# First graph's records summed by bf16 one-hots times three bf16 parts, in place of fp32 matmuls

**Trace summary.** One profiled execution on the slowest core, in us unless ns is written; L12 is line 12 of the kernel. 1 busy time (PEld: TensorE's weight loads), 2 busy tenths in 40 slices (PEclk: granted clock), 3 DMA queues, 4 the chain that ended last, 5 costly groups with the idle time before them and its releaser, 6 DMA issues.

```text
span 6144.2 us, 74550 instructions
## 1 busy us (share of the span) xinstructions
PE 3818.4 (62%) x18406; PEld 2718.0 (44%) x18407; DVE 2687.1 (44%) x8082; ACT 1397.1 (23%) x1920; POOL 4467.5 (73%) x4521
## 2 busy tenths in 40 slices
PE   0000000089899999999950555655578888888870
PEld 0000000089755555555530555555455555555550
DVE  8998000044433333333320555555474444444447
ACT  7874000000022222222210000000033434343430
POOL 2888777777777777777777777777777777777770
PEclk9999999955599999999985777787768888989875
DMA  6123222433200000000001333333502112111126
GB/s 241 32 40 103 53 53 53 91 76 78 45 10 6 6 9 5 6 9 6 5 9 23 104 104 105 105 104 104 103 4 26 30 30 30 30 30 30 30 28 220
DMA packets 516272, 334.11 MB, mean 54 GB/s; under 512 B 389400, under 2 KB 439342, under 8 KB 514254
## 3 DMA queue, kind: packets, MB, share of 16 engines
q0 software_dynamic: 157568, 149.16, 12.1%
q1 hardware_dynamic: 311624, 110.08, 7.4%
q10 hardware_dynamic: 46982, 73.94, 3.8%
HBM read 228.14 MB, written 103.89 MB: 54 GB/s over the span
## 4 chain that ended last, share of the span: by engine, by line
POOL 54%; issue 22%; DMA 9%; PE 7%; DVE 4%; SPq 2%; ACT 1%; POOLq 0%; DVEq 0%; ACTq 0%
POOL rec L738 39%; POOL rD L771 9%; POOL rH L760 6%; PE psum L1762 4%; DMA rH<-xl,mring 3%; DMA rD<-gat,mring 2%; PE psum L1829 2%; DMA rD<-rO 2%; DMA rec<-rD,iring 1%; DVE rX L1421 1%; SPq L565 1%; DMA mring<-rec 1%; PE psum L1865 0%; DVE rD L790 0%; DVE rD L792 0%
## 5 line engine op out<-in xcount | busy, mean ns | idle before, releaser
L738 POOL DMA_INDIRECT rec<-pring,iring x1806 | 1739.1, 963 | 561.6 <-issue 561.6
L771 POOL DMA_INDIRECT rD<-gat,mring x1088 | 1034.5, 951 | 357.1 <-issue 345.1
L738 POOL DMA_INDIRECT rec<-rD,iring x782 | 900.4, 1151 | 339.1 <-issue 231.4
L1762 PE MATMUL psum<-rO,rH 128*128 128x128 f32 x3328 | 601.0, 364 | 666.6 <-DMA rH<-xl,mring 629.3
L760 POOL DMA_INDIRECT rH<-xl,mring x832 | 790.7, 950 | 278.3 <-issue 246.7
L1762 PEld LDWEIGHTS psum<-rO,rH 128*128 128x128 f32 x3328 | 581.4, 276 | 686.4 <-issue 269.5
L1177 DVE TENSOR_TENSOR rB<-rB,psum 128x256 f32 x832 | 350.1, 421 | 485.2 <-PE psum L1762 410.7
L1511 ACT ACTIVATE rH<-psum,bnf 128x512 f32<-128x512 f32 x416 | 323.6, 778 | 873.9 <-PE psum L1679 873.9
L1085 DVE SCALAR_TENSOR_TENSOR rX<-psum,gate,rX 128x256 f32 (+1 forms) x416 | 181.1, 479 | 778.6 <-PE psum L1693 773.8
L1829 PE MATMUL psum<-rB,rS 128*128 x832 | 477.0, 713 | 4.5 <-issue 4.4
L1837 PE MATMUL psum<-rS,rH 128*128 128x256 f32 x1664 | 416.9, 407 | 3.0 <-DVE ham L1287 3.0
(11 more groups left out here) (269 smaller groups left out, 4854.6 us busy)
## 6 DMA issues: line engine op xcount, KB each, us to landing
rec<-pring,iring POOLq DMA_INDIRECT x1806
rec<-rB SPq DMA_DIRECT2D x52, 528.0 KB, 15.1
rS<-rec ACTq DMA_DIRECT2D x104, 264.0 KB, 2.8
rB<-experts_out SPq DMA_DIRECT2D x13, 2048.0 KB, 10.9
rD<-in_edge_attr SPq DMA_DIRECT2D x45, 544.0 KB
rD<-gat,mring POOLq DMA_INDIRECT x1088
rH<-xl,mring POOLq DMA_INDIRECT x832, 2.8
experts_out<-ham ACTq DMA_DIRECT2D x52, 256.0 KB, 2.0
```

Of the source, the lines that this page charges most:

```text
L738: pool.indirect_dma_start(records[n], bass.IndirectOffsetOnAxis(ap=iring[:, s, c:c + 1], axis=0), record, None).then_inc(s_sc[s], 16)
L771: pool.indirect_dma_start(r2[:, s, c * GW:(c + 1) * GW], None, gat_d[:], bass.IndirectOffsetOnAxis(ap=mring[:, s, c * R2:c * R2 + 1], axis ...
L1762: mm = pe.matmul(bank[4 * s + c // 2][:, at:at + P], rows1[:, s * SC + c, k * P:(k + 1) * P], oh[:, s * SC + c, :], start=True, stop=True)
```

**Timings so far.**

| what | value |
|---|---|
| median of 3 runs | 6138.71 us (6136.11 to 6141.01) |
| the profiled execution's own time | 6145.88 us |
| its span | 6144.2 us |
| TensorE (PE) busy | 3818.4 us, 62% |
| TensorE weight loads (PEld) | 2718.0 us, 44% |
| VectorE (DVE) busy | 2687.1 us, 44% |
| ScalarE (ACT) busy | 1397.1 us, 23% |
| GpSimd (POOL) busy | 4467.5 us, 73% |
| chain that ended last, by engine | POOL 54%, issue 22%, DMA 9%, PE 7%, DVE 4% |
| stretch of graph 0's sums | 1250 to 1627 us |

**Computes.**

```python
def _L0_gnn_ref(x, edge_index, edge_attr, u, batch, W1, b1, W2, b2):
    n = x.shape[0]                                   # 6250
    src = edge_index[0]                              # 100000 edges
    sums = jax.ops.segment_sum(edge_attr, src, num_segments=n)          # 64 features, fp32
    counts = jax.ops.segment_sum(jnp.ones((edge_attr.shape[0],), edge_attr.dtype), src, num_segments=n)
    edge_attr_agg = sums / jnp.maximum(counts, 1.0)[:, None]
    u_expanded = u[batch]
    combined = jnp.concatenate([x, edge_attr_agg, u_expanded], axis=1)
    h = jax.nn.relu(combined @ W1 + b1)
    return h @ W2 + b2

x = x + _L0_gnn_ref(_layernorm(x, axis=-1), edge_index, edge_attr_64, ...)
x = x + _L0_ffn_ref(_layernorm(x, axis=-1)[None], ...)[0]
x = x + _L1_gnn_ref(_layernorm(x, axis=-1), ..., edge_weight, src, dst)
x = x + _L1_ffn_ref(_layernorm(x, axis=-1)[None], ..., edge_index)[0]
```

**Modification.** The one-hot of a chunk is made in bf16, for all eight chunks of a half of the ring at once. A feature, in fp32, is taken as three bf16 parts: `record16` is the upper half of the word, `rest1` is the feature minus that part and is again read by its upper half, and `rest2` is what then remains, read by its upper half. The three parts add up to the feature exactly. TensorE multiplies the one-hot with each part, into the same place in PSUM: three bf16 products for each chunk. The number within the bucket and the 1.0 are exact in bf16, so only the first product has 66 columns and the others have 64. VectorE does three wide operations for a half where it did eight one-hots, and TensorE waits once for each half, not once for each chunk.

```diff
--- before.py
+++ after.py
@@ -236,6 +236,8 @@
         rD = Region("rD", 3 * TG * D)
         aring = rD.take(2, SS, A0)
         rD.restart()
+        rest1, rest2 = rD.take(2 * SC, EA), rD.take(2 * SC, EA)
+        rD.restart()
         xln, xT = rD.take(TG, D), rD.take(KD, W)
         rD.restart()
         ohT = rD.take(2 * SC, P, dt=BF16)
@@ -272,6 +274,7 @@
         zero = rO.ap[:, 2 * SC * P - 512:2 * SC * P]
         ident = sb("ident", [P, P])
         identb = sb("identb", [P, P], BF16)
+        iotab = sb("iotab", [P, P], BF16)
         ones = sb("ones", [P, P])
         nch = sb("nch", [64, 3])
         nchi = sb("nchi", [64, 1], I32)
@@ -331,6 +334,11 @@
         zero_l, zero_r = zero[:, 0:P], zero[:]
         acc0f = acc0.rearrange("p t w -> p (t w)")
         zero_l0, zero_r0 = acc0f[:, 0:P], acc0f[:, 0:512]
+
+        def upper(a, w):
+
+            return a.rearrange("p c w -> p (c w)").bitcast(BF16).rearrange("p (c w t) -> p c w t", w=w, t=2)[:, :, :, 1]
+        record16, rest1_16, rest2_16 = upper(oring, A0), upper(rest1, EA), upper(rest2, EA)
 
 
         by_k = lambda a: a.rearrange("(k p) n -> p k n", p=P)
@@ -1028,6 +1036,7 @@
                 v.wait_ge(s_idx[s], 16 * ITERS[0])
             v.memset(X[:, whole_tiles:TPAD, :], 0.0).then_inc(s_pre, 1)
             d.add(v.memset(acc0, 0.0))
+            d.add(v.tensor_copy(iotab[:], iota[:]))
             v.memset(xl3, 0.0).then_inc(s_xl3, 1)
             signal(s_par)
 
@@ -1036,8 +1045,11 @@
                 for s in range(2):
                     v.wait_ge(s_bld[s], i * 16 + 16)
                     v.wait_ge(s_mm[s], i * SC + FREE)
-                    for c in range(SC):
-                        v.tensor_scalar(oh[:, s * SC + c, :], iota[:], oring[:, s * SC + c, EA:EA + 1], None, ALU.is_equal).then_inc(s_oh[s], 1)
+                    part = slice(s * SC, (s + 1) * SC)
+                    v.tensor_tensor(rest1[:, part, :], oring[:, part, 0:EA], record16[:, part, 0:EA], ALU.subtract).then_inc(s_oh[s], 1)
+                    v.tensor_tensor(ohb[:, part, :], iotab[:].unsqueeze(1).broadcast_to([P, SC, P]), record16[:, part, EA:EA + 1].broadcast_to([P, SC, P]), ALU.is_equal).then_inc(s_oh[s], 1)
+                    v.wait_ge(s_oh[s], i * 3 + 2)
+                    v.tensor_tensor(rest2[:, part, :], rest1[:, part, :], rest1_16[:, part, :], ALU.subtract).then_inc(s_oh[s], 1)
             for s in range(2):
                 v.wait_ge(s_mm[s], C0 * SC + FREE)
             own()
@@ -1651,9 +1663,13 @@
                 for s in range(2):
                     _, at = nc.values_load_multi_w_load_instructions(off0[:, bass.ds(i * (2 * SC) + s * SC, SC)], engines=PE_ONLY, min_val=0, max_val=7 * 512 - A0, skip_runtime_bounds_check_because=CLAMPED)
                     pe.wait_ge(s_bld[s], i * 16 + 16)
+                    pe.wait_ge(s_oh[s], i * 3 + 3)
+                    pe.sem_inc(s_ppass, 1)
                     for c in range(SC):
-                        pe.wait_ge(s_oh[s], i * SC + (c + 1))
-                        pe.matmul(sumbank0[:, bass.ds(at[c], A0)], oh[:, s * SC + c, :], oring[:, s * SC + c, :], start=False, stop=False, skip_group_check=True).then_inc(s_mm[s], 1)
+                        n = s * SC + c
+                        pe.matmul(sumbank0[:, bass.ds(at[c], A0)], ohb[:, n, :], record16[:, n, :], start=False, stop=False, skip_group_check=True)
+                        pe.matmul(sumbank0[:, bass.ds(at[c], EA)], ohb[:, n, :], rest1_16[:, n, :], start=False, stop=False, skip_group_check=True)
+                        pe.matmul(sumbank0[:, bass.ds(at[c], EA)], ohb[:, n, :], rest2_16[:, n, :], start=False, stop=False, skip_group_check=True).then_inc(s_mm[s], 1)
 
             def turn(source, banks, j0=0):
```

**Estimate beforehand.** The prediction took GpSimd's one-after-another record scatters to bound the kernel. The sum on the path was 0 us, with a few microseconds possible through GpSimd's pace, giving 6138 us, range 6131 to 6147.

**After the run.** Run time went up by 0.72%.

The changed kernel takes 6182.99 us (median; 6180.26 to 6185.99), the kernel before 6138.8 us in the same comparison: 1.0072 of it, 95% interval 1.0055 to 1.009. It is slower by 44 us. The profiled execution took 6180.26 us, its span is 6178.5 us.

A forecast was written before the change was run, and what follows sets the result against it.

The forecast's parts named there:

- GpSimd bounds the kernel here: Where the change acts, GpSimd, not TensorE, bounds: 1,806 scatters, each 963 ns and about 0.3 us of issue.
- the branch with the first graph's sums: VectorE's last piece there ends at 3183.6 us, GpSimd turns to the gathers at 3346.8 us: some 160 us of slack.
- 2,496 bf16 products: TensorE's added products of 66 or 64 columns in the sums stage, replacing 1,664 fp32 passes: between 107 and 437 us.
- whatever the stage gains or loses: The 376 us sums stage grows by 67 us at worst; gain or loss only alters TensorE's wait, 0 us on the path.
- The upper bound: Highest total claimed for TensorE's added bf16 products in the sums stage: 437 us.
- the nearest row: Profile row used to size TensorE's products: a bf16 product of 20 columns, 175 ns long, 43 ns busy when overlapping.
- VectorE's present work: VectorE's 175 us busy in the sums stage costs GpSimd about 1 us in all; changing it, a few microseconds.

The follow-up runs named there:

- TensorE's part of the change alone: Changed kernel with one-hots by eight narrow bf16 operations, no subtractions, all three products taking the feature's upper half; 6136.37 us against 6135.94 us.

**Why the prediction was wrong.**

The prediction was 6138 us, no change, and the kernel takes 44 us more. The main cause: the change makes the one-hots of eight chunks with one wide comparison that reads two inputs from SBUF, and a GpSimd scatter (an indirect DMA that writes 128 records) that starts during it stands until it is over. There are 104 such comparisons of 1.22 us while GpSimd, which sets the end of the kernel up to there, sends scatters of 0.96 us. In the trace of the changed kernel 50 of some 270 scatters of this stage take 1.7 to 2.0 us, each begun within a comparison; together they lost 46 us. In the kernel before, with this comparison added and nothing else done with it, the time rose from 6138.84 to 6187.04 us. In the changed kernel with the two subtractions taken out and the comparison left, it was 6179.85 us. With the comparison made narrow again and the subtractions left, it was 6140.22 us.

Point by point:

- *GpSimd bounds the kernel here, and the branch with the first graph's sums has some 160 us of slack.* Right. TensorE's wait for the first gathered rows was 196 us before and 233 us after, and the time of every variant that was run follows the moment when GpSimd has sent its scatters.
- *2,496 bf16 products take between 107 and 437 us in all, and whatever the stage gains or loses does not reach the end.* Right on the path, and right in the busy time: TensorE is busy for 153 us with them, 152 us of the stretch of 376 where it was 370. The upper bound was too low as a sum of lengths, since one product is 242 ns long and not the 175 ns of the nearest row (605 us for all 2,496), but they overlap. The stage kept its length, since TensorE now waits 257 us in it for VectorE's last subtraction. With TensorE's part of the change alone the stage ended 44 us earlier, and the time was 6136.37 us against 6135.94 us; with the comparison kept and the subtractions taken out it ended 67 us earlier, and the time was 44 us longer.
- *VectorE's present work costs GpSimd about 1 us, and a change of that work is worth a few microseconds.* This is the step that failed. The 1 us came from comparing GpSimd's pace within the stage and behind it, and it was carried from the old operations to the new ones as if VectorE's busy time were what counts. The old ones are narrow tensor_scalar operations that read one tensor from SBUF; the new ones are tensor_tensor operations that read two. The term measured 44 us: 260 scatters in 376 us where there had been 295. With the same three operations at the same lengths, but the second input of each in PSUM, it was gone (6133.46 us against 6135.94 us). That kernel subtracts a constant, so it leaves out the right sums, but its operations are the same in kind and length. The old operations' cost was under-read as well: that kernel's scatters are 6 us shorter in sum than those of the kernel before. The pace behind the stage, 1.272 us for each, was no measure of an undisturbed GpSimd: with the second inputs in PSUM it sent 299 scatters in the 376 us of the stage, one in 1.258 us.
Why the subtractions cost so little in the change can be read from its trace: it is the moments at which scatters happen to start. 50 scatters are held by the first subtraction, nearly all of them begun with 0.2 us of it left, and lose 3 us in all; none is held by the second. Around a comparison that holds nothing, 52 scatters are held by subtractions and lose 18 us (1751.0 against 1732.7 us for the 1,806 scatters of the second and third graphs, both kernels with the comparison's input in PSUM). Around narrow one-hots 27 are held by subtractions and lose 2 us, and the 1,806 got 6 us longer (1742.4 against 1736.8 us). For scatters that start at any moment alike, the estimate for 208 operations of 0.69 us is 22 us (a stretch of 0.52 us in which a start is held, a mean loss of 0.26 us). In the change VectorE takes up two halves of the ring of records every 7.2 us (52 times in 376 us), and GpSimd's long scatters come 7.2 to 7.4 us apart, five scatters from one to the next. So the same places of the two cycles meet again and again.

What stays open: which read or write of a scatter is the one that waits was not isolated, and no run moved the phase of the two engines on its own.

**What to carry to other kernels.**

Where GpSimd's indirect DMAs set the pace, look at the operands of every VectorE operation beside them: two inputs in SBUF hold a scatter that starts within the operation, for nearly the operation's full length at worst, and a long operation both catches more scatters and costs each of them more. Moving the small, constant input to PSUM took the comparison's hold away at the same length of operation, and a form with one tensor input took away nearly all of it. A pace measured beside one kind of operation says nothing of another kind: when a change has no direct part on the critical path, list the kinds of instructions that it adds beside the engine that is on it.

**What the runs showed of the hardware.**

- A held scatter ends 0.83 us behind the end of the VectorE operation (two inputs in SBUF), whatever that operation is (comparison of 1.22 us or subtraction of 0.69 us), where its usual length is 0.96 us. Held are scatters that start 0.05 us or more behind the operation's start. Those that start up to 0.17 us ahead of it or within its first 0.04 us are free (0.95 to 0.96 us), and so are those that start in its last 0.13 us.
- A scatter that starts within 0.04 us of VectorE's operation stretches that operation slightly: a comparison to at most 1.30 us from 1.22 us, a subtraction to at most 0.76 us from 0.69 us.
- The narrow one-hots, with one SBUF tensor and a scalar column each, hold GpSimd slightly: scatters of up to 1.1 us (0.96 us undisturbed), and 1739.1 against 1732.7 us over all 1,806.
- The bf16 comparison of 128x1024 took 1.22 us with both inputs bf16 in SBUF, and 1.22 us with one of them fp32 in PSUM.
